# Split expert weights kept in an HBM scratch tensor after the first tile

**Profiler page.** How to read it: one execution, slowest core, us unless ns; L and a number is a source line. 1 busy time by engine, 2 the same in 40 slices (tenths; PEclk the granted TensorE clock), 3 DMA queues, 4 the chain that set the end, 5 groups by cost and what they waited for, 6 DMA issues and landing times. The chain is left out here.

```text
span 1833.4 us, 25467 instructions
## 1 busy us (share of the span) xinstructions
PE 1655.7 (90%) x7232; PEld 1261.5 (69%) x7232; DVE 1175.8 (64%) x1999; ACT 1196.7 (65%) x2231; POOL 1274.3 (70%) x1025
## 2 busy tenths in 40 slices
PE   3688989889898979898699999997999999999998
PEld 2355766767676757686366666664788888888887
DVE  5668677686959586564466666662556665665655
ACT  2236575756575655676277787885677777777776
POOL 3568597777878676667177777776567676767765
PEclk8788999999999999999699999998899999999999
DMA  3012222122121222332000000000233333333331
GB/s 116 1 46 58 64 62 65 59 62 71 57 71 58 69 58 75 94 98 63 1 1 1 1 2 0 1 1 18 75 94 102 98 93 103 98 98 96 100 93 52
DMA packets 115177, 108.96 MB, mean 59 GB/s; under 512 B 7003, under 2 KB 81888, under 8 KB 115040
## 3 DMA queue, kind: packets, MB, share of 16 engines
q1 hardware_dynamic: 115040, 107.39, 19.8%
HBM read 105.27 MB, written 2.10 MB: 59 GB/s over the span
## 5 line engine op out<-in xcount | busy, mean ns | idle before, releaser
L465 POOL TENSOR_TENSOR ARENA_R<-ARENA,ARENA_R 128x512 fp32r<-128x512 f32 x384 | 573.6, 1495 | 330.5 <-ACT ARENA_R L460 328.9
L557 DVE TENSOR_TENSOR ARENA<-ARENA,pair 128x512 f32<-128x512 f32 x512 | 350.0, 684 | 415.8 <-PE pair L340 330.4
L517 ACT ACTIVATE ARENA<-bank 128x512 f32<-128x512 f32 x512 | 305.0, 596 | 319.9 <-PE bank L340 319.2
L338 PE MATMUL pair<-ARENA_R 128*128 128x512 f32 x1064 | 423.2, 398 | 44.4 <-ACT ARENA L918 19.1
L339 PE MATMUL pair<-ARENA_R 128*128 128x512 f32 x1064 | 417.7, 393 | 0.0
L340 PE MATMUL pair<-ARENA_R 128*128 128x512 f32 x1064 | 417.4, 392 | 0.0
L527 ACT ACTIVATE ARENA_R<-ARENA 128x512 fp32r<-128x512 f32 x512 | 319.6, 624 | 57.8 <-DVE ARENA L557 57.4
L533 DVE TENSOR_TENSOR ARENA_R<-ARENA,ARENA_R 128x512 fp32r<-128x512 f32 x384 | 313.7, 817 | 0.0
L842 POOL TENSOR_TENSOR ARENA_R<-ARENA,ARENA_R 128x512 fp32r<-128x512 f32 x192 | 249.5, 1313 | 79.9 <-ACT ARENA L1026 76.4
L338 PEld LDWEIGHTS pair<-ARENA_R 128*128 128x128 f32 x1064 | 202.8, 191 | 104.0 <-ACT ARENA L918 22.5
L338 PE MATMUL bank<-ARENA_R 128*128 128x512 f32 x568 | 242.4, 427 | 19.2 <-DVE ARENA L1502 14.4
(11 more groups left out here) (213 smaller groups left out, 2252.4 us busy)
## 6 DMA issues: line engine op xcount, KB each, us to landing
ARENA<-in_L_ffn_Wg_dram SPq DMA_DIRECT2D x128, 256.0 KB, 2.6
ARENA<-in_L_ffn_Wu_dram SPq DMA_DIRECT2D x128, 256.0 KB, 2.6
ARENA<-in_L_ffn_Wd_dram SPq DMA_DIRECT2D x128, 256.0 KB, 2.8
X<-in_L_attn_a_x_dram SPq DMA_DIRECT2D x8, 256.0 KB, 5.7
out_dram<-X SPq DMA_DIRECT2D x8, 256.0 KB, 3.2
CST<-in_tables_dram SPq DMA_DIRECT2D x1, 835.5 KB, 5.0
ARENA<-in_tables_dram SPq DMA_DIRECT2D x1, 768.0 KB, 5.2
CST<-in_tables_dram SPq DMA_DIRECT2D x1, 256.0 KB, 4.9
```

The costliest lines, as they stand in the source:

```text
L338: pe.matmul(dst, wh, xh, start=start, stop=False)
L465: g.tensor_tensor(WL[:, x % 2, part, :], WS[:, x % 2, part, :], WH[:, x % 2, part, :].bitcast(F32), ALU.subtract).then_inc(F.wl, 1)
L517: act.activation(SG[:, c % 2, :], bank[c % 2], ACT.Silu).then_inc(F.sil, 1)
L557: v.tensor_tensor(HF[:, c % FC, :], SG[:, c % 2, :], bank[2 + c % 2], ALU.mult).then_inc(F.mul, 1)
```

**Old kernel.**

- time, median of 3: 1833.88 us (1832.88 to 1835.54)
- profiled execution: its own time / span: 1835.51 us / 1833.4 us
- TensorE busy: 1655.7 us, 90%
- VectorE busy: 1175.8 us, 64%
- ScalarE busy: 1196.7 us, 65%
- GpSimd busy: 1274.3 us, 70%
- DMA moved: 108.96 MB, mean 59 GB/s
- mean granted TensorE clock: 0.956

**Computes.**

```python
def _L0_ffn_ref(hidden_states, Wg, Wu, Wd):      # Wg, Wu [8, 128, 512], Wd [8, 512, 128], float32
    x = hidden_states.reshape(-1, H)
    def expert_step(acc, w):
        wg, wu, wd = w
        h = jax.nn.silu(x @ wg) * (x @ wu)
        return (acc + h @ wd, None)
    acc, _ = jax.lax.scan(expert_step, jnp.zeros_like(x), (Wg, Wu, Wd))
    return acc.reshape(B, S, H)
...
x = x + _L0_attn_a_ref(_layernorm(x, axis=-1), ...)   # linear attention with a scan over the tokens
x = x + _L0_ffn_ref(_layernorm(x, axis=-1), L0_ffn_Wg, L0_ffn_Wu, L0_ffn_Wd)
x = x + _L0_attn_b_ref(_layernorm(x, axis=-1), ...)   # causal softmax attention, 16 heads
x = x + _L0_ffn_ref(_layernorm(x, axis=-1), L0_ffn_Wg, L0_ffn_Wu, L0_ffn_Wd)
```

**Change tried.** The buffers WH and WL become one buffer W2 with both halves of a part side by side, and a tensor in HBM of the same layout is added. In the first pass (x = 0 to 7) the weights are fetched and split as before, and SyncE also stores each split part of 512 KB in the scratch tensor. From x = 8 on SyncE waits once until all is stored, and then fetches the split parts of 512 KB straight into W2, once TensorE has done the last product with what lay there. ScalarE and GpSimd do no splitting of weights from then on.

```diff
-        WH = take(2, 3, FFN, dt=F32R)
-        WL = take(2, 3, FFN, dt=F32R)
+        W2 = take(2, 3, 2, FFN, dt=F32R)
...
+        split = nc.dram_tensor("split_weights", [NE, 3, P, 2, FFN], F32, kind="Internal").ap()
...
             act.wait_ge((F.wload0, F.wload1)[x % 2], 48 * (x // 2 + 1))
             after(act, (F.gate, F.up, F.d)[part], FC * (x - 1))
-            act.activation(WH[:, x % 2, part, :], WS[:, x % 2, part, :], ACT.Copy).then_inc(F.wh, 1)
+            after(act, (F.store0, F.store1)[x % 2], 48 * (x // 2))
+            act.activation(W2[:, x % 2, part, 0, :], WS[:, x % 2, part, :], ACT.Copy).then_inc(F.wh, 1)
...
+        def store_split(sp, x, part):
+
+            sp.wait_ge(F.wl, 3 * x + part + 1)
+            sp.dma_start(split[x, part], W2[:, x % 2, part, :, :].bitcast(F32)).then_inc((F.store0, F.store1)[x % 2], 16)
+
+        def load_split(sp, x, part):
+
+            landed = (F.sg, F.su, F.sd)[part]
+            after(sp, landed, 16 * (x - NE))
+            sp.wait_ge((F.gate, F.up, F.d)[part], FC * (x - 1))
+            sp.dma_start(W2[:, x % 2, part, :, :].bitcast(F32), split[x % NE, part]).then_inc(landed, 16)
+
+        def weights_ready(pe, x, part):
+
+            if x < NE:
+                pe.wait_ge(F.wl, 3 * x + part + 1)
+            else:
+                pe.wait_ge((F.sg, F.su, F.sd)[part], 16 * (x - NE + 1))
...
-            return None if part is None or x == NE * NT or x == 2 * NE * NT else (x, part)
+            return None if part is None or x >= NE else (x, part)
...
             if k == 0:
-                pe.wait_ge(F.wl, 3 * x + 1)
+                weights_ready(pe, x, 0)
             after(pe, F.sil, G - 1)
-            split_product(pe, bank[c % 2], WH[:, u, 0, cols], WL[:, u, 0, cols], XTH[:, f % 2, :],
+            split_product(pe, bank[c % 2], W2[:, u, 0, 0, cols], W2[:, u, 0, 1, cols], XTH[:, f % 2, :],
                           XTL[:, f % 2, :]).then_inc(F.gate, 1)
...
-            for x in range(2, 2 * NE * NT):
+            for x in range(NE):
+                for part in range(3):
+                    if x + 2 < NE:
+                        load_part(sp, x + 2, part)
+                    store_split(sp, x, part)
+            sp.wait_ge(F.store0, 24 * NE)
+            sp.wait_ge(F.store1, 24 * NE)
+            for x in range(NE, 2 * NE * NT):
...
+                if x == NE * NT:
+                    sp.wait_ge(B.q2_ready, 2 * NSEQ)
                 for part in range(3):
-                    load_part(sp, x, part)
+                    load_split(sp, x, part)
```

More of the change, by code:

```diff
@@ L315, in program @@
                       "q2_ready q2_used t_ready t_used pl vhi pv os turn oc ro o ot otc out done")
-        F = sems("f", "wload0 wload1 wh wl gate up sil mul hh hl hlp d ys back done")
+        F = sems("f", "wload0 wload1 store0 store1 sg su sd wh wl gate up sil mul hh hl hlp d ys back done")
         stored = sem("stored")
@@ L459, in hi_part @@
             after(act, (F.gate, F.up, F.d)[part], FC * (x - 1))
-            act.activation(WH[:, x % 2, part, :], WS[:, x % 2, part, :], ACT.Copy).then_inc(F.wh, 1)
+            after(act, (F.store0, F.store1)[x % 2], 48 * (x // 2))
+            act.activation(W2[:, x % 2, part, 0, :], WS[:, x % 2, part, :], ACT.Copy).then_inc(F.wh, 1)
         def lo_part(g, x, part):
             g.wait_ge(F.wh, 3 * x + part + 1)
-            g.tensor_tensor(WL[:, x % 2, part, :], WS[:, x % 2, part, :], WH[:, x % 2, part, :].bitcast(F32),
-                            ALU.subtract).then_inc(F.wl, 1)
+            g.tensor_tensor(W2[:, x % 2, part, 1, :], WS[:, x % 2, part, :],
+                            W2[:, x % 2, part, 0, :].bitcast(F32), ALU.subtract).then_inc(F.wl, 1)
+        def store_split(sp, x, part):
[11 more added lines that the diff above has]
+                pe.wait_ge((F.sg, F.su, F.sd)[part], 16 * (x - NE + 1))
         def part_at(f, c):
@@ L480, in ffn_pe @@
             if k == 0:
-                pe.wait_ge(F.wl, 3 * x + 1)
+                weights_ready(pe, x, 0)
             after(pe, F.sil, G - 1)
-            split_product(pe, bank[c % 2], WH[:, u, 0, cols], WL[:, u, 0, cols], XTH[:, f % 2, :],
+            split_product(pe, bank[c % 2], W2[:, u, 0, 0, cols], W2[:, u, 0, 1, cols], XTH[:, f % 2, :],
                           XTL[:, f % 2, :]).then_inc(F.gate, 1)
             if k == 0:
-                pe.wait_ge(F.wl, 3 * x + 2)
+                weights_ready(pe, x, 1)
             after(pe, F.mul, G - 1)
-            split_product(pe, bank[2 + c % 2], WH[:, u, 1, cols], WL[:, u, 1, cols], XTH[:, f % 2, :],
+            split_product(pe, bank[2 + c % 2], W2[:, u, 1, 0, cols], W2[:, u, 1, 1, cols], XTH[:, f % 2, :],
                           XTL[:, f % 2, :]).then_inc(F.up, 1)
@@ L499, in down @@
             if k == 0:
-                pe.wait_ge(F.wl, 3 * x + 3)
+                weights_ready(pe, x, 2)
             pe.wait_ge(*lo_done(G))
-            split_product(pe, bank[4], WH[:, u, 2, cols], WL[:, u, 2, cols], HH[:, k, :], HL[:, k, :],
+            split_product(pe, bank[4], W2[:, u, 2, 0, cols], W2[:, u, 2, 1, cols], HH[:, k, :], HL[:, k, :],
                           start=(c == 0), stop=(c == CH - 1)).then_inc(F.d, 1)
@@ L847, in slot @@
                         one_rstd(g, n_f, NT, MV3, SM3)
-                    for part in range(3):
-                        if closing(t, b, k, (0, 8 + part)):
-                            lo_part(g, NE * NT, part)
                     if nxt.real() and (b, k) in ((0, 9), (1, 1)):
@@ L1007, in slot @@
                         f_hi(act, NT, bank[0])
[L1008 to L1011, removed]
                     if k == OUT_STEP + 4 and live(t, b, 2):
```

**Effect.** Faster: a run takes 3.2% less time than it did.

| | before | after |
|---|---|---|
| time, median | 1833.57 us (1832.88 to 1835.54, 4 runs) | 1774.86 us (1774.33 to 1775.33, 4 runs) |
| ratio | | 0.9678 (0.9661 to 0.9695), 58.7 us less |
| span of the profiled execution | 1833.4 us | 1772.3 us |

The first fence has the lines of the page after the change that answer to the earlier trace rows, with the group of VectorE's low halves of the hidden values.

What follows compares the result with a forecast made beforehand. TensorE was taken as the bound behind attention B, and as losing time to waits and clock beside attention A. Direct wait 7, other waits 16 and clock 3 us summed to 26 us, so 1808 us, range 1786 to 1829 us.

Steps and rivals of the forecast that it cites:

- its term for TensorE's clock: Beside attention A, the steadier TensorE was to give back perhaps 3 us through the clock, granted at 0.96 before.
- 7 + 16: Beside attention A, 7 us from TensorE's wait for the low halves and 16 us from its other waits.
- at most 1 to 2 us: Second run of the experts, behind attention B: TensorE is the bound, so no gain expected, 1 to 2 us at most.
- the DMA for two thirds used: Second run: 1.5 MB an expert in 8.1 us, about 195 GB/s, two thirds of about 296 GB/s while moving.
- The strongest way to the other side, fetches at 150 GB/s: Doubled fetches at only 150 GB/s: an expert takes 10.5 us, second run 150 us more, about 1960 us; slower 0.09.
- the whole direct wait: TensorE's wait for the weights' low halves while attention A runs, 6.7 us, should go entirely.
- a third of TensorE's other waits: Beside attention A, shorter ScalarE and GpSimd queues give back perhaps a third of the other 47 us, 16 us.
- the windows that the prediction added up, 150 to 690 us: Six windows with attention A beside the experts, holding about 54 us without a TensorE product.
- The first pass, taken to cost 1 to 2 us: The first tile gains nothing; its stores and the wait for them at its end cost 1 to 2 us at most.

**Why the change gained more than twice what was predicted.**

**The main cause.** The kernel became faster by 58.7 us (1833.57 to 1774.86 us) because GpSimd no longer does 360 subtractions of weights. With nothing but those put back, their result unused, the kernel took 1821.9 us: 47 of the 59 us were gone again. With only ScalarE's 360 roundings put back it took 1783.1 us, 8 us. With both it took 1834.7 us, the time of before within 0.2%.

**What failed in the prediction.** It failed in its term for TensorE's clock, 3 us where the traces show 18.9 us, and in two stages that it put at nothing or next to nothing, the end of attention B and the second run of the experts, worth 14.8 us together.

**The subtractions cost in two ways.** GpSimd works in order, and attention's steps stand behind the weights' subtractions. In place of the subtractions, powers of a few elements hold its queue and move almost no data: of 1.72 us each they cost 29 us, of 1.41 us each 19 us. At the subtractions' 1.53 us that makes some 23 us, and some 18 us if the durations beside attention A are taken (1.85, 1.59 and 1.56 us). The other 24 to 29 us, again an estimate, are put down to the conflict of GpSimd with VectorE in SBUF. VectorE's subtraction with both inputs in SBUF takes 896 ns in the tiles beside attention A before, 803 after, 1008 with GpSimd's subtractions alone put back, and 816 to 831 with the powers. VectorE's products on attention's scanned rows, also with both inputs in SBUF, went from 1713 to 1016 ns, and TensorE's longest waits before were for them (8.1 us in three tiles, 4.0 after). VectorE's product of the hidden values, with one input in PSUM, takes 678 or 679 ns in each of these runs. This rule stands in the Trainium skill, SBUF — State Buffer, under Who interferes with whom: a VectorE instruction with two SBUF inputs contends with a GpSimd instruction that reads SBUF, and one with at most one SBUF input, outside the 2-port perf modes, doesn't. The traces agree on both halves.

**Where the 61 us came from, beside the forecast.** The two profiled spans differ by 61.1 us. The stage beside attention A is taken here as the six tiles of the first run of the experts behind the first one.

| | forecast | measured |
|---|---|---|
| TensorE's waiting beside attention A | 23 us (7 + 16) | 27.7 us |
| TensorE's clock there | 3 us | 18.9 us less busy time for the same products |
| end of attention B | nothing | 7.3 us |
| second run of the experts | not in the sum, at most 1 to 2 us | 7.5 us |

These four make 61.4 us; the rest of the kernel is 0.3 us slower.

**Right: where most of the gain lies, and that the doubled fetches fit.** The prediction put nearly all of the gain into the stage where attention A runs beside the experts, in TensorE's waits for attention's chain rather than in its wait for weights. 47 of the 61.1 us lie before the point where attention A has run out. The prediction also took the DMA for two thirds used in the second run of the experts, and it was used to 0.56; an expert's 1.5 MB came in time, and TensorE has no wait left in six tiles of that run. The same page of the Trainium skill, in that section, says that DMA never contends with a compute engine. With both kinds of work put back, and the DMA moving 127 GB/s in place of 64, VectorE was busy for 226.6 us of three tiles where it had been busy for 226.3 us before, which agrees. The strongest way to the other side, fetches at 150 GB/s, did not come: they ran at 194 GB/s through the second run.

**Wrong, and the largest miss: 3 us for the clock.** In three tiles beside attention A the same 1133 matmuls kept TensorE busy for 271.90 us before and 263.07 after, at a granted clock of 0.97 and 1.00, which is 2.9 us a tile. Over the six tiles TensorE's busy time fell by 18.9 us, so the clock gave about six times its 3 us; the granted clocks of these stretches (0.95, 0.97 and 0.98 before, 0.98, 1.00 and 1.00 after) account for an estimated 17 us of it. While attention A runs, the clock before falls to 1.2 GHz for short spells, 30.7 us in all from 194 to 800 us; after the change there is none there. In the trace after, the waits of TensorE that set attention's steps are shorter (the longest for the scanned products 1.3 us in place of 2.4). In the three tiles a microsecond of waiting taken away came with about 0.65 us more from the clock. It was GpSimd's work that held the clock down: with only its subtractions put back four tiles beside attention A had a clock of 0.97 again, with only ScalarE's roundings 1.00. The Trainium skill, TensorE: Matmul & The Clock Gate, Part 1, says that the array's default state is throttled and that activity releases the throttle; the rows agree in direction.

**Right in size, but by luck: 7 + 16 us of waiting.** The prediction gave back the whole direct wait and a third of TensorE's other waits. For three tiles beside attention A that rule makes 5.3 us and a third of 23.3 us, 13.1 us in all, and 13.6 us were measured (28.6 to 15.0 us). The third had no row behind it, and the parts do not hold. The direct wait, the 6.7 us in which TensorE waited for the weights' low halves, was worth nothing by itself: with both kinds of work put back and only this wait left out, the three tiles took 300.32 us against 300.49, and other waits took its place, most of them for VectorE and 0.6 us for the fetches. It was one of several chains that end at nearly the same time. So the other chains gave more than a third, and VectorE's getting faster, which the prediction didn't count, is among the reasons (on the page before, its form with both inputs in SBUF took 817 ns and the one with an input in PSUM 684). Of the 4.7 us by which the six tiles exceed the 23 us, most lies in the last of them, where attention A runs out: the waiting there fell from 11.7 to 2.9 us, and the windows that the prediction added up, 150 to 690 us, end before most of it. The direct wait it took off was read from a longer stretch, 150 to 780 us.

**Wrong: at most 1 to 2 us in the second run of the experts.** Six tiles there gained 7.5 us, 1.3 us each. TensorE was busy for 398.85 of 404.87 us before, but its one wait a tile, where the next tile's input is transposed, is a chain over the other engines. These are waits of the kernel before in those six tiles:

```profile
POOL ARENA_R L465 <- ACT ARENA_R L460: 118.9, 49, 2.9
...
ACT ARENA L421 <- POOL SM L401: 9.0, 6, 1.5
PEld bank L427 <- issue: 8.5, 6, 1.4
PE bank L427 <- ACT ARENA L421: 6.0, 6, 1.0
```

GpSimd stood in its queue waiting for ScalarE's rounding (L465 for L460), its layer-norm steps (L401) came late behind that, ScalarE's scaling (L421) waited for them, and TensorE's transpose (L427) for that: 6.0 us in six tiles, with nothing of the kind after. Neither engine's work alone brings the wait back: with roundings or subtractions alone a tile took 66.2 us, with both and the wait between them 67.5.

**Left out of the sum: the end of attention B.** There 7.3 us went away (59.41 to 52.11 us): 3.1 us of TensorE's waiting and 4.2 us of its busy time, as the clock rose from 0.83 to 0.90. Most of it is GpSimd's queue again: with its subtractions put back alone the stretch took 57.6 us, with powers in their place 57.7 and 58.5, with the roundings alone 53.3. The first pass, taken to cost 1 to 2 us for its stores and the wait for them, cost next to nothing: from the input split of its tile to that of the second tile took 77.0 us in place of 76.8.

**What stays open.** The split between held queue and conflict in SBUF rests on two runs with powers whose durations the profile shows only roughly. The subtractions put back alone don't wait for ScalarE and so lie against VectorE's work otherwise than before (1008 ns against 896), so that their share of the conflict may be a little larger than it was in the kernel before. The subtractions alone and the roundings alone give back 47 and 8 us, 55 in all, and both together 60; part of the rest is the second run's wait, which needs both. How much of the clock's part belongs to which wait wasn't separated, and that the busy time at 1.00 and at 0.97 differs by the clock alone is read from the granted clock, as no run held the waits and changed only the clock.

**What to carry to other kernels.**

Where, as here, a nearly saturated engine still waits 10% of the time for chains over three engines, work taken off an in-order queue that feeds these chains is worth more than the row of its own wait says, and that row by itself may be worth nothing. Price it by the queue (what stands behind the work), by what it does to its neighbour (here VectorE's subtraction with both inputs in SBUF, 896 ns before and 803 after, while its product with one in PSUM stayed at 678 or 679), and by the clock (here about 0.65 us for each microsecond of waiting). A result that doesn't change from tile to tile is worth storing in HBM even at twice the traffic, where the DMA has room (here it was used to 0.56 at most in the stretches shown) and the fetches are asked for early enough.

**What the runs showed of the hardware.**

- GpSimd's elementwise power is expensive for its size: the shortest took 1.04 us for 4 elements a partition, 1.31 for 6 and 1.62 for 8, and the mean was 1.41 us for 6 and 1.72 for 8.
- GpSimd is slowed by VectorE too. Its attention product of 128x512 took 2.02 us on the mean before and 1.72 after; in the trace after, single ones of these products take 1.31 us and others 2.17, and those of 2.17 us overlap for 1.04 us with VectorE's product on the scanned rows, which has both inputs in SBUF, where the short ones don't overlap with it.
- Fetches of 512 KB as rows of 4 KB moved at 346 GB/s while moving, against 296 GB/s before for 256 KB as rows of 2 KB and 512 bytes; one took 4.8 us to land in place of 2.6 to 2.8.
